# A GpSimd iota of 256 columns behind each row gather of a graph-attention kernel

## The chip, the cores and the metric

The kernel runs on one core of one Trainium2 chip. The metric is device microseconds of one execution; a lower number is better. All five engines of the core take part: PE (TensorE, matrix products), DVE (VectorE), ACT (ScalarE), POOL (GpSimd), and SP, which issues the plain DMAs. The row gathers are indirect DMAs, issued by POOL.

## The reference

One layer of graph attention with a feed-forward part, over 6,250 nodes of 256 features and 100,000 edges sorted by destination, 8 heads of 32:

```python
q = (feat @ Wq.T + bq).reshape(n, H, HD)      # k and v alike
score = jnp.einsum('ehd,ehd->eh', q[edge_dst], k[edge_src])
score = jnp.clip(score / math.sqrt(HD), -10.0, 10.0)
...
alpha = ex / den[edge_dst]                    # softmax over the edges of a destination
wv = jax.ops.segment_sum(alpha[:, :, None] * v[edge_src], edge_dst, num_segments=n).reshape(n, C)
y = wv @ Wp.T + bp
x = feat + y
h = _layernorm(x, ln_g, ln_b)
h = jax.nn.gelu(h @ W1.T + b1, approximate=False) @ W2.T + b2
return x + h
...
x = _layernorm(x + _L0_gnn_ref(x, src, dst, ...), axis=-1)
```

## The kernel before

It is written by hand, engine by engine: each engine has its own program in a block, and semaphores order them. There is no planner; an engine does its instructions in the order in which they are written.

First comes a projection: K and V rows of all nodes are computed and stored in device memory as `kv_rows`, 512 floats a node (lines 869 to 897). POOL meanwhile clears constants, writes a few iotas (lines 793 to 815) and gathers 32 tiles of x rows by source (line 819). These 32 edge tiles get their K and V rows by a product on chip later (`project_x`), so that they need no gather of `kv_rows`.

Then come the edges. They are cut into tiles of 128, four tiles to a batch, 196 batches in all (`BATCHES`), two batches to a pair, eight batches to a turn (`SLOTS`); the function `turns` runs the body `edges(turn, r, parity)` of each engine, the first turns and the last written out and those between in a loop. For a batch n:

- POOL gathers the K and V rows of the sources of each tile into `kv[:, i, t, 0:2C]` with `gather_rows` (its instruction is put to line 400), 128 rows of 2 KB, four gathers a batch and three in a batch that has an x tile. The slot i is n mod 8. Before the first gather of a batch POOL waits for the q rows of batch n - 3 (`Q_LAG`, semaphore `s_qe`), before the third for the tile sums of batch n - 6 (`SUM_LAG`, semaphore `s_part`), which is more than the slot, last used by batch n - 8, needs. With every fourth batch it also waits for the indices `src_sb`, which SP loads.
- PE lays the q rows of the destinations out over the edges in `quad` with a one-hot product (line 933).
- DVE multiplies `kv` by `quad` into `prod` (line 1607, `products`), once the gathers have landed, sums by head into `score` (line 1614), clips (1621), and multiplies V by the exponentials that ACT has taken (line 1627, `weight`, two batches behind the products).
- PE sums the weighted rows by destination with another one-hot product (line 942, `sums`), and ACT and SP store the sums of a pair.

Between these steps each engine does a share of the nodes that are already complete, 256 of them (a superblock) in a turn: normalising the sums, the output projection (line 454), the layer norm, the two feed-forward products (lines 482 and 502). After the last gather the last batches and the last two superblocks remain.

POOL does nothing in the loop but wait and gather. The semaphore `s_gate_pool` is only counted up, between one wait and the next; nobody waits for it.

Of the kernel before, what the change touches and what calls it, by code (L numbers as in the profile page):

```python
# [4 lines left out]
P = 128  # L5
# [7 lines left out]
TILES = 4  # L13
# [3 lines left out]
WIN = 32  # L17
WINDOW_STARTS = (0, 10, 25, 41)
PAIR_TILES = 2 * TILES
Q_LAG = 3  # L20
SUM_LAG = 6
STORE_ROWS = 80
# [25 lines left out]
def configure(nodes, edges):  # L48
# [25 lines left out]
    CHECKED = PAIRS // 4  # L74
    LAST_TILES = FULL_TILES - (PAIRS - 1) * PAIR_TILES

# [14 lines left out]
def x_tiles(turn, i):  # L91
    if not isinstance(turn, int):
        return (X_TILE,) if i == X_SLOT else ()
    return tuple(t for u, b, t in X_TILES if (u, b) == (turn, i))
# [18 lines left out]
def gnn_program(nc, xT, x, x_src, w_qkvT, b_kv, wpT, b_rows, ln_gb, w1T, b1, w2T, edge_src, edge_dst, edge_dstT,  # L113
# [10 lines left out]
    with ctx:  # L124
        def sb(name, shape, dt=f32, stack=ctx):
            return stack.enter_context(nc.sbuf_tensor(name, shape, dt))

        def sem(name):
            return ctx.enter_context(nc.semaphore(name))

        iota_row = sb("iota_row", [P, P])
        iota_col = sb("iota_col", [P, 1])
        ident = sb("ident", [P, P])
# [28 lines left out]
        onehotT = sb("onehotT", [P, 4, 2 * P], f32r)  # L162
        onehot = sb("onehot", [P, 4, PAIR_TILES, WIN])
        qwin = sb("qwin", [P, 4, 2, C], f32r)
# [32 lines left out]
        beyond = sb("beyond", [P, EDGE_COLS], f32, early)  # L197
        parts = sb("parts", [P, 3, PAIR_TILES + 1], f32, early)
        tile_start = sb("tile_start", [P, 2, TILES], f32, early)
# [49 lines left out]
        s_src = [sem(f"src_in{t}") for t in range(4)]  # L249
        s_drow = [sem(f"dst_rows_in{t}") for t in range(2)]  # L250
        s_iota = sem("iota_in_psum")
        s_tstart = sem("tile_starts_ready")
        s_start = sem("window_starts_ready")
        s_dist = sem("distances_ready")
# [76 lines left out]
        s_gate_pool = sem("gate_pool")  # L331
# [13 lines left out]
        def x_rows(k):  # L345
            if k >= X_EARLY:
                return xg[:, k - X_EARLY]
            return hid[:, k] if k < FC else z[:, k - FC]

        def exists(n, count):  # L350
            return 0 <= n < count if isinstance(n, int) else True

        def turns(eng, body):
            for turn in range(LOOP_FROM):
                body(turn, turn // 2, turn % 2)
            if LOOPED:
                with eng.Fori(LOOP_FROM // 2, LOOP_FROM // 2 + LOOPED) as r:
                    body(2 * r, r, 0)
                    body(2 * r + 1, r, 1)
            for turn in range(LOOP_FROM + 2 * LOOPED, TURNS):  # L360
                body(turn, turn // 2, turn % 2)

        def gathered(n):
            if not isinstance(n, int) or n < SLOTS:
                return TILES
            return sum((n // 2 * PAIR_TILES + 2 * t + n % 2) * P < EDGES for t in range(TILES))

# [6 lines left out]
        def general_tiles(eng, window_start=None, group_start=None, tile=None, window_end=None):  # L374
            with eng.Fori(0, WINDOWS) as w:
                if window_start:
                    window_start(w)
                with eng.Fori(0, HALVES) as g:
                    if group_start:
                        group_start(w * HALVES + g, g)  # L380
                    for i in range(HALF if tile else 0):
                        tile((w * HALVES + g) * HALF + i, w * HALVES + g, i)
                if window_end:
                    window_end(w)
# [14 lines left out]
        def gather_rows(rows, index):  # L399
            return nc.gpsimd.indirect_dma_start(  # L400
                out=rows, out_offset=None, in_=kv_dram,
                in_offset=bass.IndirectOffsetOnAxis(ap=index, axis=0))
# [388 lines left out]
        @block.gpsimd  # L791
        def _(pool):
            nc.gpsimd.memset(ident[:], 0.0).then_inc(s_ident, 1)
            nc.gpsimd.memset(agg_in[:], 0.0).then_inc(s_const, 1)
            nc.gpsimd.memset(x_in[:], 0.0).then_inc(s_const, 1)
            nc.gpsimd.iota(iota_row[:], [[1, P]], base=0, channel_multiplier=0,
                           allow_small_or_imprecise_dtypes=True).then_inc(s_const, 1)
            nc.gpsimd.iota(iota_col[:], [[0, 1]], base=0, channel_multiplier=1,
                           allow_small_or_imprecise_dtypes=True).then_inc(s_const, 1)
            nc.gpsimd.memset(one_col[:], 1.0).then_inc(s_const, 1)  # L800
            nc.gpsimd.iota(node_ends[:], [[SB, CHECKED]], base=FIRST_ROWS, channel_multiplier=0,
                           allow_small_or_imprecise_dtypes=True).then_inc(s_const, 1)
            nc.gpsimd.iota(q_ends[:], [[SB, Q_CHECKED]], base=EARLY_Q * SB - STORE_ROWS, channel_multiplier=0,
                           allow_small_or_imprecise_dtypes=True).then_inc(s_const, 1)
            pool.wait_ge(s_const, 7)
            for i in range(TILES):
                if i:
                    pool.wait_ge(s_placer, i)
                nc.gpsimd.iota(place_row[WIN * i:WIN * (i + 1), :], [[0, 1]], base=WINDOW_STARTS[i],
                               channel_multiplier=1, allow_small_or_imprecise_dtypes=True).then_inc(s_placer, 1)  # L810
            nc.gpsimd.memset(one_rows[:].bitcast(f32), 1.0).then_inc(s_const, 1)
            pool.wait_ge(s_ident, 1)
            pool.wait_ge(s_placer, TILES)
            nc.gpsimd.affine_select(out=ident[:], in_=ident[:], compare_op=ALU.not_equal, fill=1.0,
                                    base=0, pattern=[[-1, P]], channel_multiplier=1).then_inc(s_const, 1)
            pool.wait_ge(s_xsrc, 16)
            for k in range(len(X_TILES)):
                pool.wait_ge(s_mm, min(4 + 14 * k // 9, KV_HALVES))
                nc.gpsimd.indirect_dma_start(
                    out=x_rows(k), out_offset=None, in_=x,  # L820
                    in_offset=bass.IndirectOffsetOnAxis(ap=x_src_sb[:, k:k + 1], axis=0))\
                    .then_inc(s_xe if k < X_EARLY else s_xg, 16)
            pool.wait_ge(s_chk, 8)
            pool.wait_ge(s_lo, 16)
            for t in range(min(ST_SLOTS, UNITS)):
                pool.wait_ge(s_kvst[t], 16 * (-(-(UNITS - t) // ST_SLOTS)))

            def edges(turn, r, parity):
                for i in range(SLOTS):
                    n = SLOTS * turn + i  # L830
                    buffer = 2 * parity + i // 4
                    if not exists(n, BATCHES):
                        continue
                    if i % 4 == 0:
                        pool.wait_ge(s_src[buffer], 16 * (r + 1))
                    for t in range(gathered(n) - len(x_tiles(turn, i))):
                        col = (i % 4) * TILES + t
                        if t == 0 and exists(n - Q_LAG, BATCHES):
                            pool.wait_ge(s_qe, n - Q_LAG + 1)
                            pool.sem_inc(s_gate_pool, 1)  # L840
                        if t == 2 and exists(n - SUM_LAG, BATCHES):
                            pool.wait_ge(s_part, n - SUM_LAG + 1)
                            pool.sem_inc(s_gate_pool, 1)
                        gather_rows(kv[:, i, t, 0:2 * C], src_sb[:, buffer, col:col + 1]).then_inc(s_kv[i], 16)

            turns(pool, edges)

            def general():
                def group(n, g):
                    pool.wait_ge(g_src, 16 * (n + 1))  # L850

                def tile(m, n, i):
                    pool.wait_ge(g_turn, m + 1)
                    pool.sem_inc(s_gate_pool, 1)
                    gather_rows(kv[:, 0, 0, 0:2 * C], src_sb[:, 0, i:i + 1]).then_inc(g_kv[i], 16)

                general_tiles(pool, group_start=group, tile=tile)

            on_general(pool, general)
# [586 lines left out]
        def _(dve):  # L1446
# [14 lines left out]
            def by_pair(ap):  # L1461
                return ap.rearrange("p (a t) -> p a t", t=PAIR_TILES)

            def over_tiles(ap):
                return ap.unsqueeze(2).broadcast_to([P, PAIRS, PAIR_TILES])

# [417 lines left out]
```

## Time and profile before

| | before |
|---|---|
| median of 3 runs | 1110.4 us |
| lowest and highest | 1109.88 and 1117.69 us |
| the profiled execution, own time | 1104.81 us |
| its span in the trace | 1102.9 us |
| PE, DVE, POOL, ACT busy | 974.9, 944.9, 748.5, 671.2 us |
| DMA, mean | 283 GB/s |

The profile describes one execution. Durations are read from it, so sums are made against its own time. POOL's busy time is that of its gathers as the profiler marks them (from a start to the last descriptor written); the moving of the data comes behind and is found with the DMA engines. "Issue" as a releaser means that an engine waited for nothing that the profile shows. The granted clock of TensorE is given as a share of 2.4 GHz. Matmuls are pipelined and their ends are modelled.

### The profile page before, as it was taken

Reading aid. Unit: us, or ns where it says so; the run is one execution under the profiler, and the core shown is the slowest. Engines: PE = TensorE matmul, PEld = TensorE weight load, DVE = VectorE, ACT = ScalarE, POOL = GpSimd, SP = SyncE. Lnnn points to the kernel's source line nnn. Section 1 sums busy time; section 2 is a strip of 40 time slices with the busy share of each in tenths; the row PEclk is TensorE's granted clock in tenths of the full one; section 3 lists DMA queues with packets and bytes.
Section 4 is the critical chain, followed back from the end, with each engine's and each line's share of the span. In section 5 each row is a group of like instructions: output and inputs, shape, how many; then the busy total and the mean of one; then the engine's idle time right before and its main releaser. Section 6 shows DMA issues by size and latency. Waiting matters only on the chain.

```text
span 1102.9 us, 25384 instructions
## 1 busy us (share of the span) xinstructions
PE 974.9 (88%) x6188; PEld 640.0 (58%) x6188; DVE 944.9 (86%) x1539; ACT 671.2 (61%) x1936; POOL 748.5 (68%) x800
## 2 busy tenths in 40 slices
PE   7997887998889979889988988989898898899896
PEld 5873344565555656656555555656556565565575
DVE  5964978999989988988998998999899989989943
ACT  3222435676677667667766766766676676577542
POOL 3455766777777777777777777777777777777300
PEclk9998787999999999999999999999999999999999
DMA  9978998999999999999999989999999999999610
GB/s 305 361 267 260 309 327 242 309 306 295 295 301 308 289 301 299 291 300 311 302 289 308 309 284 302 310 290 306 301 301 288 302 311 289 295 308 306 183 36 31
DMA packets 154884, 312.23 MB, mean 283 GB/s; under 512 B 32199, under 2 KB 73125, under 8 KB 154790
## 3 DMA queue, kind: packets, MB, share of 16 engines
q0 software_dynamic: 61536, 200.85, 57.4%
q1 hardware_dynamic: 93254, 110.43, 31.2%
q14 instruction: 72, 0.59, 0.2%
q8 instruction: 22, 0.36, 0.1%
HBM read 270.02 MB, written 41.16 MB: 282 GB/s over the span
## 4 chain that ended last, share of the span: by engine, by line
PE 26%; issue 23%; DVE 22%; DMA 13%; ACT 7%; POOL 7%; DVEq 1%; SPq 1%; ACTq 0%; POOLq 0%
DMA kv<-kv_rows,src_sb 10%; DVE score L1614 8%; POOL kv L400 7%; PE quad L866 6%; PE bank L482 4%; DVE kv L1627 4%; DVE prod L1607 3%; PE bank L502 2%; PE bank L942 2%; PE quad L933 2%; PE bank L968 2%; DMA agg_in<-agg_rows 2%; PE bank L921 1%; PE quad L482 1%; ACT hid L495 1%
## 5 line engine op out<-in xcount | busy, mean ns | idle before, releaser
L400 POOL DMA_INDIRECT kv<-kv_rows,src_sb x750 | 711.7, 949 | 242.5 <-issue 209.9
L1607 DVE TENSOR_TENSOR prod<-kv,quad 128x1024 f32<-128x1024 f32 x196 | 239.0, 1219 | 67.8 <-DMA kv<-kv_rows,src_sb 40.3
L1627 DVE TENSOR_TENSOR kv<-kv,bank 128x1024 f32<-128x1024 f32 x196 | 237.7, 1213 | 2.7 <-ACT kv L1200 2.7
L1614 DVE TENSOR_REDUCE score<-prod 128x32 f32<-128x1024 f32 x196 | 237.4, 1211 | 0.8
L482 PE MATMUL bank<-hT,w_sb 128*128 128x256 f32 x736 | 185.2, 396 | 0.4 <-ACT hid L490 0.4
L502 PE MATMUL bank<-w_sb,hid 128*128 128x256 f32 x736 | 173.8, 385 | 0.0
L933 PE MATMUL quad<-qwin,onehotT 32*128 32x256 f32 x1568 | 101.8, 334 | 70.8 <-DVE prod L1607 65.4
L933 PEld LDWEIGHTS quad<-qwin,onehotT 32*128 32x128 f32 x1568 | 61.7, 188 | 162.4 <-issue 81.8
L482 PEld LDWEIGHTS bank<-hT,w_sb 128*128 128x128 f32 x736 | 140.4, 196 | 26.2 <-issue 1.5
L942 PE MATMUL bank<-kv,onehot 128*32 128x264 f32 x1568 | 130.6, 405 | 26.3 <-ACT acc_sb L1214 17.3
L502 PEld LDWEIGHTS bank<-w_sb,hid 128*128 128x128 f32 x736 | 137.1, 191 | 23.0 <-issue 5.6
L1199 ACT ACTIVATE bank<-clipped 128x32 f32<-128x32 f32 x196 | 38.6, 197 | 172.7 <-DVE kv L1627 136.4
L490 ACT ACTIVATE hid<-bank,b_sb 128x256 f32<-128x256 f32 x184 | 77.3, 471 | 66.7 <-PE bank L482 66.7
L921 PE MATMUL bank<-staged,place 128*128 128x264 f32 x196 | 71.9, 450 | 8.5 <-ACT staged L1208 6.9
L942 PEld LDWEIGHTS bank<-kv,onehot 128*32 128x32 f32 x1568 | 31.6, 109 | 82.0 <-issue 63.7
L968 PE MATMUL bank<-wqkv_in,xgT 128*128 128x512 f32 x120 | 66.5, 681 | 0.0
L866 PE MATMUL quad<-wkv_sb,xT_parts 128*128 128x512 f32 x288 | 65.8, 390 | 0.0
L866 PEld LDWEIGHTS quad<-wkv_sb,xT_parts 128*128 128x128 f32 x288 | 54.5, 189 | 11.4
L1214 ACT ACTIVATE acc_sb<-bank 128x264 f32<-128x264 f32 x98 | 37.5, 383 | 36.3 <-PE bank L921 36.0
L1192 ACT ACTIVATE onehotT<-distance,one_col 128x256 fp32r<-128x256 f32 x98 | 49.8, 508 | 9.1
L454 PE MATMUL bank<-wp_sb,wvT 128*128 128x256 f32 x200 | 51.6, 402 | 0.0
L1187 ACT ACTIVATE distance<-dst_rows,minus_start 128x256 f32<-128x256 int32 x98 | 49.3, 503 | 0.1
(163 smaller groups left out, 1276.5 us busy)
## 6 DMA issues: line engine op xcount, KB each, us to landing
qwin<-q_rows SPq DMA_DIRECT2D x392, 64.0 KB
dst_rows<-edge_dstT SPq DMA_DIRECT2D x50, 256.0 KB
q_rows<-q_next SPq DMA_DIRECT2D x25, 512.0 KB, 5.1
kv_rows<-kv_out SPq DMA_DIRECT2D x24, 512.0 KB, 4.5
kv<-kv_rows,src_sb POOLq DMA_INDIRECT x750
agg_rows<-acc_sb SPq DMA_DIRECT2D x98, 82.5 KB
xT_sb<-xT SPq DMA_DIRECT2D x25, 256.0 KB, 5.1
xq_sb<-xT SPq DMA_DIRECT2D x25, 256.0 KB
```

The source lines that it names most:

```text
L400: return nc.gpsimd.indirect_dma_start(out=rows, out_offset=None, in_=kv_dram, in_offset=bass.IndirectOffsetOnAxis(ap=index, axis=0))
L482: last = nc.tensor.matmul(bank[:, j * SB:(j + 1) * SB], w1_sb[:, k * HIDDEN + f * P:k * HIDDEN + (f + 1) * P], hT[:, k], start=(k == 0), s ...
L490: last = nc.scalar.activation(hid[:, f], bank[:, j * SB:(j + 1) * SB], ACT.Identity, bias=b1_sb[:, f:f + 1])
L502: last = nc.tensor.matmul(bank[:, a * C:(a + 1) * C], hid[:, f, a * P:(a + 1) * P], w2_sb[:, f * C:(f + 1) * C], start=False, stop=(a == 1 ...
L866: last = nc.tensor.matmul(rows, lhsT, rhs, start=(n == 0), stop=(n == len(passes) - 1))
L921: nc.tensor.matmul(bank4[:, 0:ACC], place[:, slot % 2], staged[:, slot % 2], start=True, stop=True)\
L933: last = nc.tensor.matmul(quad[:, i, 0:C], onehotT[rows, slot // 2, cols], qwin[rows, slot // 2, part], start=(part == 0), stop=(part == 1))
L942: last = nc.tensor.matmul(bank4[WIN * i:WIN * (i + 1), 0:ACC], onehot[:, slot // 2, TILES * (slot % 2) + i, :], kv[:, slot, i, C:KVW], sta ...
L968: last = nc.tensor.matmul(bank[:], columns[:, j], wqkv_in[:, j, C:3 * C], start=False, stop=(j == KC - 1))
L1607: nc.vector.tensor_tensor(prod[:, slot % 2].rearrange("p (i c) -> p i c", c=C), kv[:, slot, :, 0:C], quad[:, :, 0:C], ALU.mult).then_inc(s ...
L1614: nc.vector.tensor_reduce(score[:, slot % 2], prod[:, slot % 2].rearrange("p (h d) -> p h d", d=HD), AX.X, ALU.add).then_inc(s_score, 1)
L1627: nc.vector.tensor_tensor(kv[:, slot, :, C:2 * C].rearrange("p i (h d) -> p i h d", d=HD), kv[:, slot, :, C:2 * C].rearrange("p i (h d) -> ...
```

## The change

Behind each gather of `kv_rows` POOL writes an iota over 256 columns and 128 partitions into a new tile `idle_rows`, which nobody reads. The last iota of a batch counts up a new semaphore `s_pause`, and from the third batch on POOL waits, ahead of a batch, for the iotas of two batches back (they write the same half of `idle_rows`, which is picked by `i % 2`), followed by one more count of `s_gate_pool`. The waits for q rows and for tile sums stand as they were. `idle_rows` takes 8 KB of each partition. The other engines' programs are the same.

```diff
+PAUSE = 256
...
+        idle_rows = sb("idle_rows", [P, 2, TILES // 1, PAUSE])
...
+            def pause(parity, t):
+                return nc.gpsimd.iota(idle_rows[:, parity, t], [[1, PAUSE]], base=0, channel_multiplier=0,
+                                      allow_small_or_imprecise_dtypes=True)
+
             def edges(turn, r, parity):
...
-                    for t in range(gathered(n) - len(x_tiles(turn, i))):
+                    if exists(n - 2, BATCHES):
+                        pool.wait_ge(s_pause, n - 1)
+                        pool.sem_inc(s_gate_pool, 1)
+                    tiles = gathered(n) - len(x_tiles(turn, i))
+                    for t in range(tiles):
                         col = (i % 4) * TILES + t
...
                         gather_rows(kv[:, i, t, 0:2 * C], src_sb[:, buffer, col:col + 1]).then_inc(s_kv[i], 16)
+                        paused = pause(i % 2, t)
+                    paused.then_inc(s_pause, 1)
```

On POOL, in the body of the loop over turns, a batch before the change and the first gather of the next one read like this (`DMA kv<-kv_rows,src_sb` is a gather, `q_rows_ready` is `s_qe`, `tiles_summed` is `s_part`, a register step prepares a wait's value):

```order
L400 DMA kv<-kv_rows,src_sb 128x512 [waits q_rows_ready]
L400 DMA kv<-kv_rows,src_sb 128x512
L400 DMA kv<-kv_rows,src_sb 128x512 [waits tiles_summed]
L400 DMA kv<-kv_rows,src_sb 128x512
L839 REGISTER_ALU
L400 DMA kv<-kv_rows,src_sb 128x512 [waits q_rows_ready]
```

In the changed kernel the same place reads like this (`pauses_done` is `s_pause`):

```order
L403 DMA kv<-kv_rows,src_sb 128x512 [waits pauses_done,q_rows_ready]
L832 IOTA idle_rows 128x256
L403 DMA kv<-kv_rows,src_sb 128x512
L832 IOTA idle_rows 128x256
L403 DMA kv<-kv_rows,src_sb 128x512 [waits tiles_summed]
L832 IOTA idle_rows 128x256
L403 DMA kv<-kv_rows,src_sb 128x512
L832 IOTA idle_rows 128x256
L844 REGISTER_ALU
L403 DMA kv<-kv_rows,src_sb 128x512 [waits pauses_done,q_rows_ready]
```

Each gather now has an iota between itself and the next, and the wait at a batch's first gather names one semaphore more.

The second place is the beginning, where POOL's first gathers of `kv_rows` stand ahead of its first wait for q rows. Before, nine gathers (batches 0 to 2, which have 3, 2 and 4) come ahead of it:

```order
L400 DMA kv<-kv_rows,src_sb 128x512 [waits kv_stored2,kv_stored1,kv_stored3,kv_stored0,src_in0,bias_lo_row_in,check_steps]
L400 DMA kv<-kv_rows,src_sb 128x512 x8
L400 DMA kv<-kv_rows,src_sb 128x512 [waits q_rows_ready]
L400 DMA kv<-kv_rows,src_sb 128x512 x3
L400 DMA kv<-kv_rows,src_sb 128x512 [waits src_in1,q_rows_ready]
```

In the changed kernel, from batch 2 to the first wait for q rows at batch 3:

```order
L403 DMA kv<-kv_rows,src_sb 128x512 [waits pauses_done]
L832 IOTA idle_rows 128x256
L403 DMA kv<-kv_rows,src_sb 128x512
L832 IOTA idle_rows 128x256
L403 DMA kv<-kv_rows,src_sb 128x512
L832 IOTA idle_rows 128x256
L403 DMA kv<-kv_rows,src_sb 128x512
L832 IOTA idle_rows 128x256
L403 DMA kv<-kv_rows,src_sb 128x512 [waits pauses_done,q_rows_ready]
```

Batch 2 is the first with the new wait; nine iotas now stand ahead of the first wait for q rows.

## Rows read from the trace of the kernel before

**Rows 1.** The page, busy time of each engine, its share of the span, instructions.

```profile
PE 974.9 (88%) x6188; PEld 640.0 (58%) x6188; DVE 944.9 (86%) x1539; ACT 671.2 (61%) x1936; POOL 748.5 (68%) x800
```

**Rows 2.** The page's costliest group: count, busy us, mean ns, idle before it, releaser.

```profile
L400 POOL DMA_INDIRECT kv<-kv_rows,src_sb x750 | 711.7, 949 | 242.5 <-issue 209.9
```

**Rows 3.** Waits of POOL: who waited for whom, us in all, times, longest.

```profile
POOL kv L400 <- issue: 209.9, 687, 0.6
POOL kv L400 <- PE bank L942: 20.4, 48, 3.7
POOL kv L400 <- PE quad L933: 12.2, 15, 7.5
```

**Rows 4.** Timeline of POOL in mid-program: start, length, instruction, idle before it.

```profile
607.87 0.95 POOL L400 DMA_INDIRECT kv<-kv_rows,src_sb  x1 [0.30 <-issue]
609.12 0.95 POOL L400 DMA_INDIRECT kv<-kv_rows,src_sb  x1 [0.30 <-PE quad L933]
```

**Rows 5.** Timeline of POOL, its last 16 gathers: the first and the last.

```profile
1014.20 0.95 POOL L400 DMA_INDIRECT kv<-kv_rows,src_sb  x1 [0.30 <-issue]
...
1032.99 0.95 POOL L400 DMA_INDIRECT kv<-kv_rows,src_sb  x1 [0.30 <-issue]
```

**Rows 6.** Two turns: busy us (instructions) of each engine, TensorE clock, DMA share, GB/s.

```profile
622.90:661.74 38.84, 34.21 (x236) 22.36 (x236) 35.20 (x55) 26.68 (x79) 29.39 (x31) 1.00 0.93 299
...
sum 77.69, PE 69.04 PEld 45.06 DVE 71.17 ACT 53.54 POOL 58.79; mean PE 34.52 PEld 22.53 DVE 35.59 ACT 26.77 POOL 29.39
```

**Rows 7.** Waits of DVE, the longest in total.

```profile
DVE prod L1607 <- DMA kv<-kv_rows,src_sb: 40.3, 28, 3.0
```

**Rows 8.** Timeline of POOL in the first 4 us: memsets and iotas.

```profile
0.73 0.20 POOL L793 MEMSET ident<- 128x128 f32 x1 [0.29 <-POOLq L1875]
0.88 0.54 POOL L794 MEMSET agg_in<- 128x528 f32 x1
1.35 0.53 POOL L795 MEMSET x_in<- 128x512 f32 x1
1.92 0.24 POOL L796 IOTA iota_row<- 128x128 f32 x1
2.12 0.14 POOL L798 IOTA iota_col<- 128x1 f32 x1
2.19 0.10 POOL L800 MEMSET one_col<- 128x1 f32 x1
```

**Rows 9.** Groups of POOL by line and shape: the iotas, mean ns of one.

```profile
L796 POOL IOTA iota_row<- 128x128 f32 x1 | 0.2, 244 | 0.0
L798 POOL IOTA iota_col<- 128x1 f32 x1 | 0.1, 140 | 0.0
```

**Rows 10.** Timelines of PE and POOL: the first q rows, two gathers that waited.

```profile
96.98 0.80 PE L933 MATMUL quad<-qwin,onehotT 32*128 32x256 f32 x8 [5.28 <-issue]
98.58 0.95 POOL L400 DMA_INDIRECT kv<-kv_rows,src_sb  x1 [7.54 <-PE quad L933]
...
162.11 0.94 POOL L400 DMA_INDIRECT kv<-kv_rows,src_sb  x1 [3.73 <-PE bank L942]
```

**Rows 11.** Chain that ended last, near its end: start, us, what.

```profile
1011.70 7.11 DMA kv<-kv_rows,src_sb
```

**Rows 12.** Line 819, gathers of x rows before the loop: their landing.

```profile
DMA to landing us min/median/max: 2.7/4.5/5.7
```

**Rows 13.** PE in stretches of 4 us: busy us (matmuls), granted clock, DMA, GB/s.

```profile
116.00:120.00 4.00, 1.49 (x25) 1.00 0.97 316
120.00:124.00 4.00, 4.00 (x13) 0.52 1.04 345
...
136.00:140.00 4.00, 3.85 (x23) 1.00 1.00 365
...
164.00:168.00 4.00, 1.23 (x11) 0.99 0.83 247
168.00:172.00 4.00, 2.17 (x10) 0.50 0.80 240
```

More of the change, by code:

```diff
@@ L251, in gnn_program @@
         s_iota = sem("iota_in_psum")
+        s_pause = sem("pauses_done")
         s_tstart = sem("tile_starts_ready")
```

## The prediction

> **What bounds the kernel now.** I read the page's busy shares first [rows 1], and they mislead: GpSimd (POOL) is the least loaded but ScalarE with 68%, PE and VectorE (DVE) stand at 88% and 86%. The costliest group shows why a share is not enough [rows 2]: 750 gathers, 949 ns each, and in front of them 242.5 us of idle time, of which 209.9 us is put to "issue", that is, to nothing that another engine did. The waits of POOL say the same from the other side [rows 3]: 687 of the gathers had an issue gap of about 0.3 us in front, and only 63 (48 and 15) had a wait on PE there, 32.6 us in all, much of which is the same 0.3 us once more. So look at the timeline [rows 4]: gathers start every 1.25 us, 0.95 us of work and a gap of 0.30 us, also in front of the gather whose wait on q rows shows as its releaser. This step has no jitter, and it holds in the middle of the program as well as at the end [rows 5].
>
> What is to be seen: an engine that never waits for anybody in the steady part sets the pace. A turn of 8 batches holds 31 gathers (the 32nd tile is projected on chip), 31 x 1.2527 = 38.83 us, and a stretch of 38.84 us has exactly 31 of them, with DVE busy 35.20 us and PE 34.21 us of it [rows 6]. DVE and PE are near the bound, but they wait for POOL (DVE 40.3 us for landing rows, 28 times [rows 7]), not POOL for them. The step of 1.2527 us is (1032.99 - 1014.20) / 15 [rows 5].
>
> **The change, part by part.** Nothing is removed. Added are 750 iotas over 256 columns, one behind each gather, and for all batches but the first two a wait on the iotas of two batches back with a gate increment.
>
> *The iota.* The trace has iotas of 128, 24 and 1 columns in the first 4 us [rows 8]. By start-to-start spacing the one of 128 columns takes 2.12 - 1.92 = 0.20 us, the one of 1 column 0.07 us, so a column costs 0.13 / 127 = 1.0 ns; the memsets give 0.15 us for 128 columns (0.73 to 0.88) and 0.47 us for 528 (0.88 to 1.35), 0.8 ns a column. For 256 columns: 0.20 + 128 x 0.8 to 1.0 = 0.30 to 0.33 us. By durations (244 and 140 ns [rows 9], 0.82 ns a column) it is 0.35 us. The iotas and memsets start before their predecessor's span ends (2.12 against 1.92 + 0.24), so the spacing is what a queue of them costs; I take 0.31 us.
>
> The Trainium skill, "Perfetto Trace Analysis", section "GPSIMD Engine Instruction", says that a GpSimd instruction's span in a profile is unreliable and should be timed by the spacing of starts. The overlapping spans of [rows 8] agree; by the durations the sum below would be 30 us higher.
>
> *What covers it.* Nothing, if the 0.30 us in front of a gather belongs to POOL's own serial work; all of it, if that gap is the sequencer preparing the next gather while the cores stand idle, since an iota of 0.31 us would fit into a gap of 0.30 us. Two rows bear on it. First, waits, gate increments and register steps that stand between two gathers do not widen the gap (0.30 us with a wait on PE and without [rows 4]), so the sequencer runs ahead of the cores. Second, a gather that really waited starts 0.80 us after the matmul that released it ended (96.98 + 0.80 = 97.78, start 98.58 [rows 10]); in a running chain only 0.30 us shows. So part of the preparation already overlaps the gather before, and what is left looks like work of the cores, which the iota must queue for as well. Bounds: 0 us a gather (hidden in the gap) and 0.35 + 0.30 = 0.65 us (the iota's span and a gap of its own). I take 0.31 us, fully additive, a step of 1.5627 us.
>
> *The new wait* is for iotas that ended a whole batch, some 6 us, earlier. Behind it on POOL stand all later gathers, but it is met when it is reached, and met waits cost nothing in [rows 4]. Without that cover it is at most one more gap a batch, 194 x 0.30 = 58 us.
>
> *The old waits.* POOL's own wait for the first q rows is 7.54 us, ending at 98.58 us [rows 10]; the nine gathers ahead of it become 9 x 0.31 = 2.8 us later, which this wait hides. The rest of the true waiting is what the start times hold over an even step: (1032.99 - 98.58) - 740 x 1.2527 = 934.4 - 927.0 = 7.4 us, the largest of them 3.73 us at 162 us [rows 10]. With a batch of 6.25 us instead of 5.01 us q rows three and sums six batches back are ready long before; the 7.4 us go.
>
> *The sum.* 740 steps lie between the gather at 98.58 us and the last at 1032.99 us. After: 98.58 + 740 x 1.5627 = 1255.0 us for the last start. Behind it stand 1102.9 - 1032.99 = 69.9 us: landing, the last batch and the feed-forward chain. A gather takes 7.11 us to land on the busy queues now [rows 11], 4.5 us (the median) in the first part [rows 12]; I take 2 us off: 67.9. Span 1322.9 us, with the 1.9 us outside it (1104.81 - 1102.9) 1324.8 us. That is 220 us over the profiled run's 1104.81 us. The timed median was 1110.4, 5.6 us above that run, so I put **1330 us**.
>
> *What is late next:* DVE at 35.6 of 48.4 us a turn and PE at 34.5 both gain 13 us of idle time; the DMA engines, 93% busy [rows 6], carry the same bytes in longer time. POOL stays the bound.
>
> **The rivals.**
>
> *Hidden in the gap (not slower).* Place: the 0.30 us in front of each gather. If the cores are idle there and the sequencer's preparation of the next gather runs beside the iota, the step grows by 0.31 - 0.30 = 0.01 us: 740 x 0.01 = 7 us, against up to 7.4 us of waits won: about 1110 us. For it speaks that 0.31 and 0.30 us are so alike and that "issue" names no cause; against it the two rows above. It decides as soon as the iota is no longer than the part of the gap in which the cores stand idle. With half the gap usable the step grows by 0.16 us: 1330 - 740 x 0.15 = 1219 us.
>
> *A dearer iota.* By durations, 0.35 us: 1360 us. With a dispatch gap of its own, 0.65 us: 1330 + 740 x 0.34 = 1582 us. Against it: no gap between neighbouring iotas and memsets [rows 8].
>
> *PE becomes the bound by its clock.* Where PE idled (1.49 us of busy time in 4 us from 116 us, 1.23 us from 164 us), the granted clock fell in the next 4 us from full (2.4 GHz) to 0.52 and 0.50, that is 1.2 GHz [rows 13]. After the change PE is idle 28% of a turn instead of 11%, so that will come oftener. It decides below a mean granted clock of 34.5 / 48.4 = 0.71: at 0.65 a turn takes 34.5 / 0.65 = 53.1 us, 4.7 us more, over 24 turns 113 us: 1443 us. Against it: the clock returns while PE works without a break (0.52 from 120 us, 1.00 from 136 us [rows 13]), and a PE that lags is a PE without breaks; the lag has three batches, 18.8 us, of room before a gather waits.
>
> The Trainium skill, "TensorE: Matmul & The Clock Gate", section "HAM oscillation — how this bites in real kernels", describes this: bursts of matmuls with waits between them each start at the low clock. The rows at 116 and 164 us agree; no row here shows a whole turn at such a duty.
>
> **How the numbers follow.** Additive at 0.25 to 0.38 us a gather (1286 to 1382 us): 0.66, and 1330 us is its middle by my price. Partly hidden, 0.05 to 0.25 us (1138 to 1286): 0.09. Hidden: 0.08. Dearer, 0.38 to 0.65: 0.10. PE bound: 0.07. The range 1260 to 1430 us holds the first case, the upper tenth of the partly hidden, the cheaper half of the dearer and most of the PE case, about 8 in 10. A measurement of this kernel tells about 1% (11 us) from no change. Within 1%: 0.07, from the hidden case. Faster by over 1%: 0.02, since no row shows POOL's pace as harmful to anything but by contention that costs DVE 40 us in all, and that could only be won with the pace kept. Slower: 0.91.
>
> **What would show it.** Right: gathers start every 1.56 us with an iota in between, POOL waits on PE near nothing, DVE's waits for landing rows grow from 40 us to some 250 us, the page's DMA share falls toward three quarters, the stretch behind the last gather stays at 66 to 72 us. Wrong: a step near 1.25 us (hidden) or over 1.65 us (dearer), POOL waits on PE that grow beyond 30 us with a granted clock near 0.7 (PE bound), or a first wait on q rows that no longer hides the first nine iotas.

## The result

| | before | changed |
|---|---|---|
| median of 10 runs, us | 1110.14 | 1274.12 |
| lowest and highest, us | 1103.31 and 1117.69 | 1272.59 and 1276.77 |
| profiled execution, its span, us | 1104.81, 1102.9 | 1271.71, 1269.9 |

The ratio is 1.1476 with a 95% interval of 1.1448 to 1.1505: slower by 15%. The forecast was 1330 us with a range from 1260 to 1430.

The page of the changed kernel, busy time of the engines, answers [rows 1]:

```profile
PE 1073.8 (85%) x6188; PEld 687.9 (54%) x6188; DVE 967.2 (76%) x1539; ACT 678.4 (53%) x1936; POOL 1033.7 (81%) x1550
```

The two groups of POOL on the same page, which answer [rows 2] and give the iota a row of its own:

```profile
L403 POOL DMA_INDIRECT kv<-kv_rows,src_sb x750 | 723.7, 965 | 123.0 <-issue 88.9
L832 POOL IOTA idle_rows<- 128x256 f32 x750 | 273.5, 365 | 4.7
```

The idle time in front of the gathers fell from 242.5 to 123.0 us. So half of the gap that had stood under "issue" was filled by the iotas, and the rest of them came on top. The timeline of POOL (start, length, idle before it), first the gather that waits for the first q rows, then two gathers with the iota between them, then the last gather of the program, answers [rows 4, 5, 10]:

```profile
94.67 0.96 POOL L403 DMA_INDIRECT kv<-kv_rows,src_sb  x1 [2.24 <-PE quad L946]
...
1180.08 0.96 POOL L403 DMA_INDIRECT kv<-kv_rows,src_sb  x1 [0.16 <-issue]
1181.04 0.37 POOL L832 IOTA idle_rows<- 128x256 f32 x1
1181.57 0.96 POOL L403 DMA_INDIRECT kv<-kv_rows,src_sb  x1 [0.16 <-issue]
...
1202.47 0.96 POOL L403 DMA_INDIRECT kv<-kv_rows,src_sb  x1 [0.16 <-issue]
```

The iota starts where the gather ends. The gap in front of the next gather is 0.16 us where it was 0.30, and the gather itself is 0.96 us long instead of 0.95. The step is (1202.47 - 1180.08) / 15 = 1.493 us, 0.240 us more than 1.2527. Over the whole program it is (1202.47 - 94.67) / 740 = 1.497 us.

POOL's waits on PE, which were 32.6 us in [rows 3], and DVE's wait for landing rows, which was 40.3 us in [rows 7]:

```profile
POOL kv L403 <- PE quad L946: 3.7, 10, 2.2
POOL kv L403 <- PE bank L955: 2.6, 16, 0.2
```

```profile
DVE prod L1620 <- DMA kv<-kv_rows,src_sb: 198.6, 110, 4.7
```

POOL now waits 6.3 us on PE in all, 2.2 us of it for the first q rows, and DVE waits for POOL's rows. A stretch of 160 us in mid-program (busy us and instructions of PE, PEld, DVE, ACT, POOL; granted clock, DMA share, GB/s) answers [rows 6]:

```profile
560.00:720.00 160.00, 138.38 (x796) 85.15 (x789) 125.31 (x185) 94.91 (x272) 142.26 (x213) 0.84 0.83 253
```

DVE is down to 78% and the DMA engines from 93% to 83%, while PE stands at 86%: its granted clock is 0.84 in this stretch instead of 1.00, so the same products take longer.

### The profile page after: what moved, and what is told of

It reads as the page before. It is cut to its first block and busy times, and to the rows that moved or that the text cites. A ratio compares the mean times of both kernels' runs of the same rounds, so it can differ in the third digit from the quotient of the medians.

```text
span 1269.9 us, 26346 instructions
## 1 busy us (share of the span) xinstructions
PE 1073.8 (85%) x6188; PEld 687.9 (54%) x6188; DVE 967.2 (76%) x1539; ACT 678.4 (53%) x1936; POOL 1033.7 (81%) x1550
## 5 line engine op out<-in xcount | busy, mean ns | idle before, releaser
L403 POOL DMA_INDIRECT kv<-kv_rows,src_sb x750 | 723.7, 965 | 123.0 <-issue 88.9
L1620 DVE TENSOR_TENSOR prod<-kv,quad 128x1024 f32<-128x1024 f32 x196 | 239.2, 1221 | 223.3 <-DMA kv<-kv_rows,src_sb 198.6
L832 POOL IOTA idle_rows<- 128x256 f32 x750 | 273.5, 365 | 4.7
L485 PE MATMUL bank<-hT,w_sb 128*128 128x256 f32 x736 | 195.9, 413 | 0.4 <-ACT hid L493 0.4
L955 PE MATMUL bank<-kv,onehot 128*32 128x264 f32 x1568 | 140.1, 432 | 27.7 <-ACT acc_sb L1227 21.5
L485 PEld LDWEIGHTS bank<-hT,w_sb 128*128 128x128 f32 x736 | 147.4, 205 | 29.3 <-issue 2.0
L934 PE MATMUL bank<-staged,place 128*128 128x264 f32 x196 | 80.3, 496 | 6.8 <-ACT staged L1221 5.3
L457 PE MATMUL bank<-wp_sb,wvT 128*128 128x256 f32 x200 | 84.3, 595 | 0.0
L955 PEld LDWEIGHTS bank<-kv,onehot 128*32 128x32 f32 x1568 | 32.6, 113 | 89.7 <-issue 72.0
L1227 ACT ACTIVATE acc_sb<-bank 128x264 f32<-128x264 f32 x98 | 37.6, 384 | 80.0 <-PE bank L934 79.9
L981 PE MATMUL bank<-wqkv_in,xgT 128*128 128x512 f32 x120 | 75.1, 758 | 0.0
L457 PEld LDWEIGHTS bank<-wp_sb,wvT 128*128 128x128 f32 x200 | 57.5, 302 | 21.4 <-issue 9.8
L1634 DVE TENSOR_SCALAR clipped<-score 128x32 f32<-128x32 f32 x196 | 58.0, 296 | 6.9
```

The costliest lines, as they stand in the source:

```text
L403: return nc.gpsimd.indirect_dma_start(out=rows, out_offset=None, in_=kv_dram, in_offset=bass.IndirectOffsetOnAxis(ap=index, axis=0))
L457: last = nc.tensor.matmul(bank6[:, a * C:(a + 1) * C], wvT[:, (a * KC + k) * P:(a * KC + k + 1) * P], wp_sb[:, k * C:(k + 1) * C], start=F ...
L485: last = nc.tensor.matmul(bank[:, j * SB:(j + 1) * SB], w1_sb[:, k * HIDDEN + f * P:k * HIDDEN + (f + 1) * P], hT[:, k], start=(k == 0), s ...
L832: return nc.gpsimd.iota(idle_rows[:, parity, t], [[1, PAUSE]], base=0, channel_multiplier=0, allow_small_or_imprecise_dtypes=True)
L934: nc.tensor.matmul(bank4[:, 0:ACC], place[:, slot % 2], staged[:, slot % 2], start=True, stop=True)\
L955: last = nc.tensor.matmul(bank4[WIN * i:WIN * (i + 1), 0:ACC], onehot[:, slot // 2, TILES * (slot % 2) + i, :], kv[:, slot, i, C:KVW], sta ...
```

## The experiments

The result left two theories open. Theory S says that the fixed part of an iota runs inside the gap in front of the next gather, and only its columns come on top. Theory T says that two thirds of its span do, whatever its width. Both agree at 256 columns, so the first runs change the width.

### One column

```diff
-PAUSE = 256
+PAUSE = 1
```

> The changed kernel with iotas of 1 column instead of 256; the new waits and gate counts stay. Theory S (the fixed part of an iota runs inside the gap in front of the next gather, only its columns, 0.95 ns each, come on top): a step of 1.25 us and the time of the kernel before, 1110 us, plus or minus 5; it also shows that the new waits cost nothing. Rival T (two thirds of an iota's whole span, 0.24 of 0.365 us, come on top): 0.09 us for the 0.14 us of one column, 1274 - 740 x 0.15 = 1163 us. If the waits cost a gap a batch: up to 1110 + 58 us.

Measured: 1121.19 us beside 1107.36 us of the kernel before, a ratio of 1.0124 (1.0087 to 1.0162). The group of the iotas and two starts that lie nine steps apart:

```profile
L832 POOL IOTA idle_rows<- 128x1 f32 x750 | 114.4, 153 | 3.7
```

```profile
699.54 0.96 POOL L403 DMA_INDIRECT kv<-kv_rows,src_sb  x1 [0.16 <-POOL idle_rows L832]
...
710.99 0.96 POOL L403 DMA_INDIRECT kv<-kv_rows,src_sb  x1 [0.16 <-issue]
```

A step of 11.45 / 9 = 1.272 us, 0.0195 us more than before; 740 of these are 14.4 us, and 13.8 us were measured. Theory T, with 1163 us, falls. Of an iota with a span of 0.153 us all but 0.02 us is hidden. S had 1110 us, plus or minus 5, and is short by that remainder. The new waits are in this kernel too. The step accounts for the whole difference, and the gap is 0.16 us both in front of a gather that waited for the iotas (the first line) and in front of one that did not (the last), so they cost nothing that can be measured.

### 128 columns

```diff
-PAUSE = 256
+PAUSE = 128
```

> The changed kernel with iotas of 128 columns. Theory S: 0.12 us a gather, a step of 1.374 us, 1274 - 740 x 0.12 = 1185 us. Rival T: 0.16 us of a span of 0.244 us, 1274 - 740 x 0.08 = 1215 us. If POOL were not the bound, the time would not follow the step.

Measured: 1202.24 us, a ratio of 1.0841 (1.0794 to 1.0888).

```profile
L832 POOL IOTA idle_rows<- 128x128 f32 x750 | 193.3, 258 | 4.5
```

```profile
699.04 0.96 POOL L403 DMA_INDIRECT kv<-kv_rows,src_sb  x1 [0.16 <-POOL idle_rows L832]
...
711.49 0.96 POOL L403 DMA_INDIRECT kv<-kv_rows,src_sb  x1 [0.16 <-issue]
```

The even step is 12.45 / 9 = 1.383 us, 0.131 us over before. From the changed kernel this gives 1274 - 740 x 0.109 = 1193 us, and 9 us more were measured. In this trace POOL still has some waits on PE (13.5 us in all, against 6.3 us in the changed kernel):

```profile
POOL kv L403 <- PE bank L955: 8.4, 19, 3.3
POOL kv L403 <- PE quad L946: 5.1, 6, 4.3
```

A few of its gathers are also longer than 1 us (their mean is 971 ns, against 965). What lengthens them was not settled. S's figure of 1185 us was too low, and T's of 1215 us too high by about as much; the step, not the time, tells them apart here.

### 448 columns

```diff
-PAUSE = 256
+PAUSE = 448
```

> The changed kernel with iotas of 448 columns. Theory S: 0.42 us a gather, a step of 1.676 us, 1274 + 740 x 0.18 = 1408 us. Rival T: 0.36 us of a span of 0.546 us, 1274 + 740 x 0.12 = 1363 us. If TensorE's lower clock made PE the bound, the time would rise by more than 740 steps give.

Measured: 1390.86 us, a ratio of 1.2562 (1.2516 to 1.2608).

```profile
L832 POOL IOTA idle_rows<- 128x448 f32 x750 | 393.0, 524 | 4.7
```

```profile
699.15 0.96 POOL L403 DMA_INDIRECT kv<-kv_rows,src_sb  x1 [0.16 <-issue]
...
710.70 0.96 POOL L403 DMA_INDIRECT kv<-kv_rows,src_sb  x1 [0.16 <-POOL idle_rows L832]
```

The step is 11.55 / 7 = 1.650 us, 0.397 us over before. From the changed kernel this gives 1274 + 740 x 0.157 = 1390 us, which is what was measured. T's 1363 us is 28 us too low. So the time follows POOL's step, though TensorE's mean granted clock over the run is down to 0.856 (0.884 in the changed kernel, 0.969 before). S had said 1408 us with 0.95 ns a column, 17 us too much; the four widths give less a column:

| columns | iota's span, us | step over 1.2527 us | span less 0.125 us |
|---|---|---|---|
| 1 | 0.153 | 0.0195 | 0.028 |
| 128 | 0.258 | 0.131 | 0.133 |
| 256 | 0.365 | 0.240 | 0.240 |
| 448 | 0.524 | 0.397 | 0.399 |

An iota behind a gather costs its span less 0.125 us: the gap shrinks by 0.14 us, and the gather is about 0.012 us longer. The costs come from the starts of gathers; how much of an iota counts as hidden depends on what the profile calls its span. The columns cost (0.397 - 0.0195) / 447 = 0.84 ns each.

### All iotas of a batch behind its last gather

```diff
                         gather_rows(kv[:, i, t, 0:2 * C], src_sb[:, buffer, col:col + 1]).then_inc(s_kv[i], 16)
-                        paused = pause(i % 2, t)
+                    for t in range(tiles):
+                        paused = pause(i % 2, t)
                     paused.then_inc(s_pause, 1)
```

> The changed kernel with the iotas of a batch in one row behind its last gather instead of one behind each gather: the same 750 iotas. Theory S (what is hidden is hidden at the border between an iota and a gather): three of four iotas stand in front of another iota and cost their spacing, 0.31 us instead of 0.24, so 3 x 0.07 us a batch more, 195 batches, 1274 + 41 = 1315 us. Rival (an iota costs 0.24 us wherever it stands): 1274 us.

Measured: 1303.67 us, a ratio of 1.1776 (1.1729 to 1.1823). The timeline of POOL around a batch's end:

```profile
699.95 0.94 POOL L403 DMA_INDIRECT kv<-kv_rows,src_sb  x1 [0.30 <-issue]
700.90 1.25 POOL L832 IOTA idle_rows<- 128x256 f32 x4
702.31 0.96 POOL L403 DMA_INDIRECT kv<-kv_rows,src_sb  x1 [0.16 <-issue]
703.58 0.95 POOL L403 DMA_INDIRECT kv<-kv_rows,src_sb  x1 [0.31 <-issue]
```

The same iotas cost 30 us more, so the rival (0.24 us wherever an iota stands, 1274 us) falls. The gap is 0.16 us in front of the one gather that stands behind an iota, and 0.30 or 0.31 us in front of the others: what is hidden is hidden once at each change from an iota to a gather. Inside a row of four the spacing is (1.25 - 0.365) / 3 = 0.295 us instead of 0.240. Of the 750 iotas 554 stand in front of another one, and 554 x 0.055 = 30 us. S had the direction; its 1315 us took 585 such iotas and 0.07 us each.

### A memset of 256 columns in place of the iota

```diff
-                return nc.gpsimd.iota(idle_rows[:, parity, t], [[1, PAUSE]], base=0, channel_multiplier=0,
-                                      allow_small_or_imprecise_dtypes=True)
+                return nc.gpsimd.memset(idle_rows[:, parity, t], 1.0)
```

> The changed kernel with a memset of the same 256 columns in place of the iota. By the spacing of the memsets in the first 4 us (0.8 ns a column) and with the fixed part hidden as theory S has it: 0.2 us a gather, 1274 - 740 x 0.035 = 1248 us. If what costs is the writing of 128 x 256 floats whatever the instruction: 1274 us.

Measured: 1239.34 us, a ratio of 1.1165 (1.1126 to 1.1204).

```profile
L832 POOL MEMSET idle_rows<- 128x256 f32 x750 | 246.2, 328 | 0.3
```

```profile
699.12 0.95 POOL L403 DMA_INDIRECT kv<-kv_rows,src_sb  x1 [0.17 <-issue]
...
710.67 0.95 POOL L403 DMA_INDIRECT kv<-kv_rows,src_sb  x1 [0.17 <-issue]
```

The step is 11.55 / 8 = 1.444 us, 0.191 us over before and 0.049 us under the iota's, and 1274 - 740 x 0.049 = 1238 us. The same number of floats is written, so that is not what costs; the shorter instruction costs less. S's 1248 us was 9 us too high: a memset costs its span less 0.137 us (0.328 - 0.191). The gap is 0.17 us here too, so the hidden part is not peculiar to the iota. What POOL does in the gap no row shows.

### Fewer gathers in the kernel before

Was POOL really the bound of the kernel before? These two runs take gathers away from it and give the same bytes to SP.

```diff
+            def load_plain_rows(turn):
+                for i in PLAIN_SLOTS:
+                    if plain(turn, i):
+                        sp.dma_start(kv[:, i, X_TILE, 0:2 * C], kv_dram[0:P, :])\
+                            .then_inc(s_plain[i], 16)
...
-                    for t in range(gathered(n) - len(x_tiles(turn, i))):
+                    for t in range(gathered(n) - len(x_tiles(turn, i)) - plain(turn, i)):
...
+                if plain(turn, slot):
+                    dve.wait_ge(s_plain[slot], 16 * turn)
```

> The kernel before, without any iota; in turns 1 to 23 one tile of 32 (slot 4, the fourth) is filled by a plain DMA of 128 rows from SP instead of a gather by POOL. This changes which rows that tile gets (the first 128 of the table); the bytes moved and the work of PE, DVE and ACT stay. If POOL's step is the bound of the kernel before: 23 x 1.2527 = 29 us less, 1081 us. Rival (the DMA engines, 93% busy, are the bound): the bytes are the same, 1110 us. Rival (DVE or PE is the bound): 1100 to 1110 us.

Measured: 1113.75 us beside 1109.45, a ratio of 1.0034 (1.0006 to 1.0061). And with `PLAIN_SLOTS = (4, 6)`, each load two slots ahead of its batch:

> As the run with one plain tile, but two tiles a turn (slots 4 and 6, the fourth tile of each), 29 gathers a turn. If POOL stays the bound: 58 us less than before, 1053 us. DVE, busy 35.2 to 36.0 us a turn, then has 36.3 us; if it or the DMA engines take over, the second tile gives less than the first: 1060 to 1080 us.

Measured: 1108.31 us, a ratio of 0.9983 (0.9945 to 1.0021). Neither gave the 29 and 58 us of a kernel that POOL bounds alone, and the 1060 to 1080 us expected of the second were missed too. The waits of POOL and of DVE in the second of these runs:

```profile
POOL kv L408 <- PE bank L955: 77.0, 62, 5.8
POOL kv L408 <- PE quad L946: 21.7, 36, 7.1
```

```profile
DVE den L413 <- DMA agg_in<-agg_rows: 20.1, 10, 6.9
DVE root L526 <- ACT hn L1289: 14.1, 22, 2.9
...
DVE prod L1622 <- DMA kv<-kv_rows,src_sb: 2.2, 2, 1.7
```

The waits have turned round. POOL waits 98.7 us on PE (32.6 us before), and DVE waits 2.2 us for landing rows (40.3 us before). The DMA engines' bytes are the same and DVE hardly waits for gathered rows, so the gathers' transfers are not what took over. The products of batches that lie eight apart, in DVE's timeline of this run, and the two turns between them:

```profile
682.92 1.22 DVE L1622 TENSOR_TENSOR prod<-kv,quad 128x1024 f32<-128x1024 f32 x1
...
720.80 1.22 DVE L1622 TENSOR_TENSOR prod<-kv,quad 128x1024 f32<-128x1024 f32 x1
...
761.25 1.22 DVE L1622 TENSOR_TENSOR prod<-kv,quad 128x1024 f32<-128x1024 f32 x1
```

```profile
682.92:720.80 37.88, 34.52 (x237) 22.52 (x236) 35.68 (x56) 26.73 (x80) 27.44 (x29) 1.00 0.98 307
720.80:761.26 40.46, 36.08 (x237) 23.64 (x236) 35.91 (x56) 26.67 (x80) 27.50 (x30) 0.96 0.92 288
```

The first of these turns took 37.88 us, 0.95 us less than POOL's 38.83 us before, with 35.68 us of it DVE's busy time, 1.2 us of its waits and about 1 us of pauses of under 0.15 us that no wait shows. The next took 40.46 us, 3.5 us of it DVE's waits, on ACT and PE. From 371 us on, turns of 37.6 to 37.9 us alternate in this run with turns of 39.4 to 40.5 us. The 22 turns from 179 us on take 38.76 us on average, with 29 gathers each, where the kernel before took 38.83 us with 31. So in this run something as long as POOL's 31 steps sets the pace in POOL's place. It is no single full engine (DVE was busy 94% and 89% of the two turns, PE 91% and 89%); PE, DVE and ACT wait for each other in it. DVE's waits for the node sums (7.4 us before) and for ACT's moments (4.8 us before) grew by 22 us together. Whether the limit is this chain itself or comes with SP, which now issues more loads between the stores of those sums, stays open.

### The same edit in the changed kernel

> The changed kernel (iotas of 256 columns) with the same plain tile as the first run of that kind: in turns 1 to 23 the fourth tile of slot 4 is filled by a plain DMA of the first 128 rows of the table from SP, so POOL has one gather and one iota less in each. This changes which rows that tile gets. If POOL's step alone bounds the changed kernel: 23 x 1.493 = 34 us less, 1274 - 34 = 1240 us. If another engine or the DMA engines stood as near behind POOL as in the kernel before, where the same edit gave nothing: about 1274 us.

Measured: 1243.24 us, 31 us less than the changed kernel; the ratio to the kernel before is 1.1202 (1.1158 to 1.1245). POOL's waits on PE there:

```profile
POOL kv L411 <- PE quad L959: 4.1, 12, 2.3
POOL kv L411 <- PE bank L968: 2.4, 15, 0.2
```

The edit that gave nothing before gives nearly all of its 34 us here. After the change POOL's step is the bound, and nothing behind it took back more than some 3 us. Before the change, a shorter POOL gained nothing: another limit of almost the same length took over, or the loads that SP issues in its place cost what was won. That those loads are cheap here, where the other engines have room, does not rule out that they cost more there.

## Why the prediction was right, and where it was off

**What bounds the kernel.** The rule that an engine that never waits sets the pace gave the right sign and the right count: 740 steps, each dearer by what the iota adds. It said too much for the kernel before. That POOL never waited showed a bound there, but not that it was the only one. For a change that lengthens POOL's step this does not matter, since a second limit of the same length then falls behind; but one gather less a turn, worth 29 us by the rule, gave nothing.

**The price of the iota** is the term that was mis-sized: 0.31 us forecast, 0.240 us measured as an even step. Of the 53.0 us by which the span was forecast too long, 48.6 us lie in the 740 steps, 3.9 us in the earlier start and 0.5 us in the end. Forecast and measured, by the terms of the sum:

| term | forecast | measured |
|---|---|---|
| start of the gather behind the first q wait, us | 98.58 | 94.67 |
| 740 steps, us | 740 x 1.5627 = 1156.4 | 740 x 1.4970 = 1107.8 |
| from the last gather's start to the span's end, us | 67.9 | 1269.9 - 1202.47 = 67.4 |
| span, us | 1322.9 | 1269.9 |

The step that failed is "fully additive". The spacing of iotas in the first 4 us [rows 8] was read as what an iota costs anywhere. The row of four iotas nearly confirms it for iotas in a row (0.295 us), but an iota between gathers costs 0.055 us less. So of the 0.07 us, 0.015 us was the price and 0.055 us the overlap that was put at nothing. Counted from the span it comes to the same: 0.365 us at 256 columns, near the 0.35 us worked out from [rows 9], less 0.125 us that the gap takes in. The two rows held for the step show that part of the preparation overlaps, but it does not follow that all of the remaining 0.30 us is work for which an iota must queue: the gap behind an iota is 0.14 us shorter.

That is the mechanism of the rival "with half the gap usable". Its price of 1219 us was too low, since it took the 0.15 us off the spacing and not off the span, but the time came out in the range of the partly hidden case (0.05 to 0.25 us, chance 0.09), just outside the likeliest one's own 1286 to 1382 us. The full range held it because its lower end had been drawn into that case: sign and bound were right by their reasons, the range held in part by luck. The shares that were to make it 8 in 10 do not follow either. From 1260 to 1430 us lie a sixth of the partly hidden case's range (26 of 148 us), not a tenth, and a quarter of the dearer one's (48 of 200 us), not a half; and the one price given for the PE case, 1443 us, lies outside. The allowance for the timed median over the profiled run was 5 us; measured were 2.4.

**The new wait** was priced at nothing; the run with one column shows that it costs nothing. **The old waits** went as forecast: what is left over the even step is 740 x (1.4970 - 1.4927) = 3 us. The first nine iotas are hidden in the wait for the first q rows, of which 2.24 us remain. That this wait ended 4 us earlier than before was not foreseen. In the other kernels with iotas or a memset it ends between 94.7 and 97.4 us, in the two without at 97.9 and 98.6 us; the cause is open. **The end** came out within 0.5 us.

**What is late next.** DVE got its idle time, 198.6 us of waits for rows (some 250 us forecast, for a longer step). The forecast's 13 us of idle time that DVE and PE were to gain a turn is all of their idle time; the gain by its own numbers is 48.4 - 38.8 = 9.6 us. PE got far less than that, 196 us of idle time over the run where it had 128: its busy time rose by 99 us for the same 6188 products. So the premise of the rival on PE's clock came true. Stretches of 4 us in the changed kernel (PE's busy time, granted clock, DMA):

```profile
612.00:616.00 4.00, 2.38 (x17) 0.79 0.96 272
616.00:620.00 4.00, 4.00 (x13) 0.50 1.03 390
620.00:624.00 4.00, 1.84 (x25) 0.85 1.00 296
624.00:628.00 4.00, 4.00 (x13) 0.57 0.67 186
628.00:632.00 4.00, 4.00 (x23) 1.00 0.59 181
```

Where PE was busy for 2.38 or 1.84 of 4 us, the clock stood at 0.50 (1.2 GHz) and at 0.57 on average in the stretch that followed, and it came back to 1.00 (2.4 GHz) while PE worked without a break. But the mean over the run, 0.884, stayed far from the 0.71 below which PE was to be the bound (34.5 / 46.3 = 0.75 with the measured step), POOL waited 6.3 us on PE, and the run with 448 columns followed POOL's step to the microsecond. The section of the Trainium skill cited for this rival ("TensorE: Matmul & The Clock Gate", "HAM oscillation — how this bites in real kernels") describes bursts that start at the low clock after a wait, and these rows agree (0.50 from 616 us, behind a stretch with 2.38 us of work). The low clock did not lengthen the program here: POOL's step left PE that much room.

The other page of the Trainium skill cited, "Perfetto Trace Analysis", section "GPSIMD Engine Instruction", says to time GpSimd by the spacing of starts rather than by spans. The spacing of the whole pair, gather and iota, is indeed what counts, 1.493 us. But in this kernel the spans do not overlap between gathers and add up to it with the gap (0.96 + 0.37 + 0.16), and the spacing taken between other neighbours was too high.

## What to carry to other kernels

Price an added instruction between the neighbours it will have: a cost read from a queue of its own kind is not its cost behind another kind, and a gap under "issue" may be half work and half room. An engine that never waits proves a bound, not the only bound. Whether a second one stands behind it shows only when the first is relieved: a slowdown of that engine may cost its full price where a speedup gives nothing. And when the engine that paces a loop is relieved, the next limit need not be a full engine: here none was busy for more than 94% of the turn that followed.

## What the runs showed of the hardware

- Gathers of 128 rows that follow each other on POOL start every 1.253 us (0.95 us and a gap of 0.30). Behind an iota or a memset the gap is 0.16 or 0.17 us. By the profile's spans 0.125 us of an iota is free there (1 to 448 columns) and 0.137 us of a memset (256 columns); against the spacing of iotas in a row, 0.295 us, an iota of 256 columns is 0.055 us cheaper.
- A column of 128 floats costs an iota 0.84 ns on POOL, from 1 to 448 columns; the memset of 256 columns has a span of 0.328 us against 0.365.
- In the changed kernel the granted clock falls to its lower level (0.50) and comes back to 1.00 within a turn (rows from 612 to 632 us). Its mean is 0.84 in the stretch of 160 us and 0.884 over the run.
